# Local layers: a tile's output product in the free columns of the values' bank, ahead of the values' projection

## The chip, the cores and the metric

One Trainium2 chip, all 8 of its cores, one launch. A core has five engines with queues of their own: TensorE (PE, matmuls into PSUM, its weight loads shown apart as PEld), VectorE (DVE), ScalarE (ACT), GpSimd (POOL) and SyncE (SP, which here issues DMAs). The engines meet only through semaphores. PSUM is eight banks of 512 float32 columns on 128 partitions. The metric is the device time in microseconds (us) of the slowest core.

## The reference

Four sequences of 1,024 tokens of 128 numbers pass two blocks. Each block normalises x, runs two branches on it and adds both to x. The last branch, which the change touches, is six local attention layers, each with a gated feed-forward part behind it (`shift_tokens` replaces the second half of a token's numbers by those of the token before):

```
for i in range(DEPTH):                                   # 6
    x = attn_layer(shift_tokens(x), Wqkv[i], q_scale[i], k_scale[i], Wo[i]) + x
    x = ffn_layer(shift_tokens(x), ln_g[i], ln_b[i], W1[i], b1[i], W2[i], b2[i]) + x
# attn_layer: 16 heads of 64, queries of a window of 32 look at 64 keys
    q, k, v = split(x @ Wqkv); l2norm and rotary turn of q and k
    return concat(softmax(8 * q @ k.T) @ v) @ Wo         # 1024 -> 128, the output product
# ffn_layer: a, gate = split(layernorm(x) @ W1 + b1)     # 128 -> 2 x 341
    return a * gelu(gate) @ W2 + b2
```

Everything is float32. The other branches (a banded attention with chosen and global keys, a small mixture of experts, an attention with a learned bias) come earlier and are not touched.

## The kernel before

Each core owns half of one sequence. For the local layers it keeps five tiles of 128 tokens in SBUF, `XF`, and `windowed_layers` runs 6 layers x 5 tiles = 30 tiles, T = 0 to 29, over them. A tile has four items, one for each group of four heads (`NG = 4`), so there are 120 items n.

The order of work is written out by hand as one software pipeline over rounds i. A table of offsets says in which round a stage runs: item n has its query and key projection (`QK`) in round n, its values' projection (`V`) in round n + 4, its scores in n + 7, its weighing of the values (`WEIGH`) in n + 9. Tile T has its output product (`Y`) in round 4T + 13, the token shift in 4T + 14, the gate half of the feed-forward widening (`GATE`) and its GELU in 4T + 17, the other half (`UP`) in 4T + 18, and the narrowing (`Y2`) in 4T + 18. So of four rounds one holds the gate of tile T - 1 and the output product of tile T. Each engine runs its stages of a round in a fixed order of its own, and queues are strictly in order.

On PE, a round of that kind is: gate(T - 1), score, turn_qk, turn_p, project, values, y(T), weigh. The next begins with score and then up(T - 1).

- `values` (L424): one 128x256 product into `psV[:, 0:256]`. The upper half of that bank is unused. ACT copies it out in `evacuate_v` (L564), the last thing of ACT's round.
- `y` (L480): eight 128x128 products summed into `py`, which is `psF[:, 0:128]`. The bank `psF` is shared by the turned x, the shifted tokens, the turned normed tokens, the gate and the up product. So y(T) waits for the semaphore `gelu` (ACT has read the gate of tile T - 1 out of `psF`), and up(T - 1) waits for `x1_full` (DVE has read y(T) out of it).
- `add_y` (L723): DVE adds y to x. In DVE's round it stands behind `sums` (L702), which waits for ACT's exponentials (L589), and ahead of `rotate`.
- `gelu` (L613 to L618): ACT loads the GELU table, runs three activations (L615), loads the old table again. In ACT's round it stands ahead of the exponentials, and score of the next round (L443, L447) waits for those.
- `next_weights` (L354 to L362): ACT issues the DMAs of the weights of a later layer, six of them for the feed-forward part at four places, in the queue just ahead of a gelu.

An fp32 product shows as two matmul records in the profile, so y is 16 of them. The records are in source lines of this kernel:

Of the kernel before, what the change touches and what calls it, by code (L numbers as in the profile page):

```python
# [32 lines left out]
P = 128  # L33
B, N, D = 4, 1024, 128
# [231 lines left out]
def windowed_layers(nc, XF, ident, w):  # L266
# [13 lines left out]
    with ExitStack() as ctx:  # L280
# [39 lines left out]
        psQK, psV, psT, psF = (m.ps("ps" + n, [P, 512]) for n in "QK V T F".split())  # L320
        psS, psO = m.ps("psS", [P, 2, 512]), m.ps("psO", [P, 2, 512])

        px, py, pshift, pfnT, pgate = psF[:, 0:P], psF[:, 0:P], psF[:, 0:D // 2], psF[:, 0:P], psF
        py2 = psO[:, 1, 3 * P:4 * P]
        pprT = psO[:, 0, P:3 * P].rearrange("p (c r) -> p c r", c=2)

# [67 lines left out]
        def _(pe):  # L394
# [24 lines left out]
            def values(n):  # L419

                T, u, t, b = place(n)
                if n:
                    pe.wait_ge(s["v_sb"], n)
                pe.matmul(psV[:, 0:GW], xsT[:, WIN + t * P:WIN + (t + 1) * P], wqkv[:, b, u, 2 * GW:3 * GW],  # L424
                          start=True, stop=True).then_inc(s["v_full"], 1)

# [47 lines left out]
            def y(T):  # L474
                ffn_there(pe, T)
                pe.wait_ge(s["oT_sb"], NG * (T + 1))
                if T:
                    pe.wait_ge(s["gelu"], T)
                for c in range(INNER // P):
                    mm = pe.matmul(py, oT[:, T % 2, c, :], wo[:, T // WT % 2, c, :], start=(c == 0),  # L480
                                   stop=(c == INNER // P - 1))
                mm.then_inc(s["y"], 1)
# [26 lines left out]

            def up(T):  # L510
                pe.wait_ge(s["gelu"], T + 1)
                pe.wait_ge(s["x1_full"], min((T * NG + UP - Y) // NG + 1, tiles))
                widen(T, 0).then_inc(s["up"], 1)

            def y2(T):
# [7 lines left out]
            for i in rounds:  # L523
                if is_tile(i - GATE):
                    gate((i - GATE) // NG)
                if is_item(i - SCORE):
                    score(i - SCORE)
                if is_tile(i - UP):
                    up((i - UP) // NG)
                if is_item(i - TURN_QK):  # L530
                    turn_qk(i - TURN_QK)
                if is_item(i - TURN_P):
                    turn_p(i - TURN_P)
                if is_tile(i - TURN_N):
                    turn_normed((i - TURN_N) // NG)
                if is_item(i - QK):
                    project(i - QK)
                if is_tile(i - SHIFT):
                    shift_tokens((i - SHIFT) // NG)
                if is_tile(i - Y2):  # L540
                    y2((i - Y2) // NG)
                if is_tile(i - X):
                    turn_x((i - X) // NG)
                if is_item(i - V):
                    values(i - V)
                if is_tile(i - Y):
                    y((i - Y) // NG)
                if is_item(i - WEIGH):
                    weigh(i - WEIGH)

        @block.scalar
        def _(act):
# [5 lines left out]

            def evacuate_v(n):
                act.wait_ge(s["v_full"], n + 1)  # L560
                if n >= VR:
                    act.wait_ge(s["pv"], n - VR + 1)
                    shifted_values_there(act, n - VR + NG)
                act.activation(v[:, n % VR], psV[:, 0:GW], ACT.Copy).then_inc(s["v_sb"], 1)  # L564
# [88 lines left out]
        def _(dve):  # L653
# [62 lines left out]

            def add_y(T):
                dve.wait_ge(s["y"], T + 1)
                if T >= 2:
                    dve.wait_ge(s["shifted"], T - 1)  # L720
                if T >= 3:
                    dve.wait_ge(s["x1b"], T - 2)
                dve.tensor_tensor(x1[:, T % 3], py, XF[:, T % WT], ALU.add).then_inc(s["x1_full"], 1)  # L723
# [1711 lines left out]
```

## Time and profile before

| | |
|---|---|
| time, median of 3 runs | 1444.27 us (1444.11 to 1522.4) |
| the profiled execution | 1446.02 us, of which the span of its slowest core is 1444.2 us |
| spans of cores 0 to 7 | 1431.6, 1438.9, 1443.9, 1441.4, 1427.6, 1444.2, 1435.2, 1443.8 us |
| core shown | 5 (the slowest) |
| local layers on core 5 | about 819 to 1437 us |

The rows of the trace are of core 5. Every time is in us from the start of the span, and "idle before" is the time an engine stood still before a group, with the work whose end released it. An engine's busy time includes the drain of the last matmul, so two neighbouring matmul groups overlap a little.

### The profile page before, as it was taken

How to read it: one execution, taken by the hardware profiler on the slowest of the kernel's cores; microseconds unless marked ns; L12 is line 12 of the kernel's file. 1: busy time of each engine (PE TensorE's matmuls, PEld its weight loads, DVE VectorE, ACT ScalarE, POOL GpSimd, SP SyncE). 2: the span in 40 equal slices, each digit the busy share in tenths (PEclk: the TensorE clock that was granted, in tenths of full speed). 3: DMA queues.
4: the chain of work that ended last, by engine and by line, in shares of the span. 5: the costliest groups of instructions: out<-in, count | busy, mean ns of one | idle time of the engine just before them, and what ended most of it. 6: DMA issues, size and time to landing. Idle time of an engine off the chain costs nothing. (4 is left out here: it accounts for less than half of the span.)

```text
span 1444.2 us, 43269 instructions; the slowest of 8 cores (1427.6 to 1444.2 us)
## 1 busy us (share of the span) xinstructions
PE 1130.7 (78%) x16917; PEld 792.8 (55%) x16917; DVE 982.9 (68%) x2489; ACT 763.7 (53%) x1823; POOL 542.0 (38%) x907
## 2 busy tenths in 40 slices
PE   3616664759998670399999389999989999999985
PEld 1414543535665540156666146776767777767764
DVE  4148776766775076278887279786877878878851
ACT  1112222226666300167776057787876778878862
POOL 2122221011111102000000078786776778878850
PEclk9867677869999685679999589999999999999995
DMA  7133000000000000432120511212211122121100
GB/s 210 38 82 63 1 1 1 3 18 4 5 4 5 20 0 8 108 100 86 67 89 24 183 31 32 75 32 59 80 60 49 57 60 76 33 64 29 32 28 10
DMA packets 50773, 69.53 MB, mean 48 GB/s; under 512 B 12608, under 2 KB 42826, under 8 KB 49500
## 3 DMA queue, kind: packets, MB, share of 16 engines
q1 hardware_dynamic: 45004, 53.82, 13.2%
q10 hardware_dynamic: 5568, 12.95, 3.0%
q8 instruction: 136, 2.23, 0.7%
q14 instruction: 65, 0.53, 0.1%
HBM read 46.58 MB, written 4.13 MB: 35 GB/s over the span
## 5 line engine op out<-in xcount | busy, mean ns | idle before, releaser
L805 POOL TENSOR_TENSOR w_turned<-w_tc,w_tsn 128x512 f32<-128x512 f32 x120 | 152.7, 1272 | 22.2 <-DVE w_tsn L680 22.0
L416 PE MATMUL w_psQK<-w_wqkv,w_xsT 128*128 128x512 f32 x240 | 129.4, 622 | 9.8 <-DVE w_tsn L680 9.0
L1382 ACT ACTIVATE a_prT<-a_psE 128x512 f32<-128x512 f32 (+1 forms) x192 | 100.9, 578 | 63.8 <-PE a_psE L1225 62.6
L589 ACT ACTIVATE w_pr<-w_psS,w_nmax 128x64 f32<-128x64 f32 x480 | 111.7, 315 | 43.1 <-DVE w_nmax L695 41.3
L833 POOL TENSOR_TENSOR w_qk<-w_turned,w_rn 128x512 f32<-128x512 f32 x120 | 128.1, 1067 | 8.5 <-POOL w_rn L820 0.8
L1653 DVE CUSTOM_DVE_ANT_0 c_z<-c_ps,c_bt 128x1024 f32<-128x1024 f32 x80 | 97.1, 1215 | 13.1 <-DMA c_bt<-bias 12.9
L1627 ACT ACTIVATE c_pr<-c_z,c_nmax 128x1024 f32<-128x1024 f32 x80 | 91.3, 1141 | 24.8 <-DVE c_nmax L1653 24.6
L702 DVE TENSOR_REDUCE w_zs<-w_pr 128x4 f32<-128x256 f32 x120 | 49.2, 410 | 68.6 <-ACT w_pr L589 68.6
L557 ACT ACTIVATE w_sq<-w_psQK 128x512 f32<-128x512 f32 x120 | 72.1, 601 | 38.1 <-PE w_psQK L416 36.9
L1570 PEld LDWEIGHTS c_ps<-ident,c_pr 128*128 128x128 f32 x640 | 72.2, 146 | 35.8 <-issue 32.4
L1570 PE MATMUL c_ps<-ident,c_pr 128*128 128x128 f32 x640 | 91.8, 289 | 0.0
L677 DVE TENSOR_TENSOR w_tc<-w_psQK,w_rot 128x512 f32<-128x512 f32 x120 | 81.8, 682 | 14.7 <-ACT w_sq L557 14.0
L680 DVE TENSOR_TENSOR w_tsn<-w_psQK,w_rot 128x256 f32<-128x256 f32 x240 | 89.4, 414 | 0.0
L788 POOL MEMSET w_qkT<- 128x512 f32 x1 | 0.5, 524 | 231.7 <-POOLq L74 231.7
L825 POOL TENSOR_TENSOR w_pr<-w_pr,w_rz 128x256 f32<-128x256 f32 x120 | 73.4, 612 | 31.2 <-DVE w_rz L709 31.2
L1428 DVE TENSOR_REDUCE a_nmax<-a_psS 128x1 f32<-128x384 f32 (+1 forms) x128 | 63.8, 519 | 25.5 <-PE a_psS L1225 23.8
L433 PE MATMUL w_psT<-ident,w_qk 128*128 128x128 f32 x480 | 77.9, 285 | 2.4 <-ACT w_qkT L580 2.4
L480 PE MATMUL w_psF<-w_wo,w_oT 128*128 128x128 f32 x480 | 65.1, 294 | 17.0 <-ACT w_gl L615 17.0
L688 DVE TENSOR_REDUCE w_ss<-w_sq 128x8 f32<-128x512 f32 x120 | 78.5, 654 | 0.0
L597 ACT ACTIVATE w_oT<-w_psO 128x256 f32<-128x256 f32 x120 | 47.0, 392 | 58.6 <-PE w_psO L470 58.4
L1660 DVE COPY c_prT<-c_ps 128x512 f32<-128x512 f32 x80 | 55.3, 692 | 28.6 <-PE c_ps L1570 28.6
L480 PEld LDWEIGHTS w_psF<-w_wo,w_oT 128*128 128x128 f32 x480 | 62.0, 208 | 22.4 <-issue 19.8
(350 smaller groups left out, 2978.9 us busy)
## 6 DMA issues: line engine op xcount, KB each, us to landing
c_bt<-bias SPq DMA_DIRECT2D x16, 768.0 KB
w_vs<-w_v SPq DMA_DIRECT2D x120, 96.0 KB, 2.1
w_wqkv<-Wqkv_dram ACTq DMA_DIRECT2D x4, 1536.0 KB
w_wqkv<-Wqkv_dram SPq DMA_DIRECT2D x2, 1536.0 KB
w_vs<-w_v SPq DMA_DIRECT2D x96, 32.0 KB, 1.9
V<-x_dram SPq DMA_DIRECT2D x4, 512.0 KB, 6.7
ln_w1T<-e_w1T_dram SPq DMA_DIRECT2D x1, 2048.0 KB
ln_w<-e_w_dram SPq DMA_DIRECT2D x1, 2048.0 KB
```

Of the source, the lines that this page charges most:

```text
L416: pe.matmul(psQK[:], xsT[:, WIN + t * P:WIN + (t + 1) * P], wqkv[:, b, u, 0:2 * GW], start=True, stop=True)\
L480: mm = pe.matmul(py, oT[:, T % 2, c, :], wo[:, T // WT % 2, c, :], start=(c == 0), stop=(c == INNER // P - 1))
L589: e = act.activation(pr[:, n % PR, c, keys], psS[:, c, keys], ACT.Exp, bias=nmax[:, n % 2, c, f:f + 1])
L677: dve.tensor_tensor(tc[:, n % 2], qkv, table[:, :, :, 0, :].broadcast_to([P, 2, GH, WD]), ALU.mult)
L680: r = dve.tensor_tensor(tsn[:, n % 2, :, :, a], qkv[:, :, :, z], table[:, :, :, 1, a].broadcast_to([P, 2, GH, 32]), ALU.mult)
L688: dve.tensor_reduce(ss[:, n // 2 % 2, n % 2], sq[:, n % 2], AX.X, ALU.add).then_inc(s["norms"], 1)
L805: pool.tensor_tensor(turned[:, n % 3], tc[:, n % 2].rearrange(flat), tsn[:, n % 2].rearrange(flat), ALU.add)\
L833: pool.tensor_tensor(qk[:, n % 2].rearrange("p (g d) -> p g d", d=WD), turned[:, n % 3].rearrange("p (g d) -> p g d", d=WD), rn[:, n // 2 ...
L1382: act.activation(prT[:, j % 2, u, 0:width], psE[n % BANKS][:, 0:width], ACT.Exp).then_inc(s["probs"], 1)
L1570: mm = pe.transpose(psT[k][:, j * P:(j + 1) * P], pr[:, n % RING, c:c + P], ident[:])
L1627: act.activation(pr[:, i % RING], z[:, i % 2], ACT.Exp, bias=nmax[:, i % 2:i % 2 + 1], scale=-1.0)\
L1653: dve.tensor_tensor_reduce(z[:, i % 2], psS(i), bt[:, h % 2, c:c + N], -1.0, 3.0e38, ALU.add, ALU.min, nmax[:, i % 2:i % 2 + 1]).then_inc( ...
```

## The change

The output product goes into columns 256 to 383 of the values' bank, and in PE's round it stands ahead of the values' projection instead of behind it. The waits follow: y(T) waits no longer for the gelu but for the values' last evacuation, which stood ahead of values anyway; up(T - 1) waits no longer for `x1_full`; and since a bank must not be written by PE while another engine reads it, `add_y` now waits for the values of that round, and both the evacuation of those values on ACT and the next values on PE wait for `x1_full`.

```diff
--- before.py
+++ after.py
@@ -320,7 +320,8 @@
         psQK, psV, psT, psF = (m.ps("ps" + n, [P, 512]) for n in "QK V T F".split())
         psS, psO = m.ps("psS", [P, 2, 512]), m.ps("psO", [P, 2, 512])
 
-        px, py, pshift, pfnT, pgate = psF[:, 0:P], psF[:, 0:P], psF[:, 0:D // 2], psF[:, 0:P], psF
+        px, pshift, pfnT, pgate = psF[:, 0:P], psF[:, 0:D // 2], psF[:, 0:P], psF
+        py = psV[:, GW:GW + D]
         py2 = psO[:, 1, 3 * P:4 * P]
         pprT = psO[:, 0, P:3 * P].rearrange("p (c r) -> p c r", c=2)
 
@@ -421,6 +422,8 @@
                 T, u, t, b = place(n)
                 if n:
                     pe.wait_ge(s["v_sb"], n)
+                if is_tile(n + V - Y - 1):
+                    pe.wait_ge(s["x1_full"], (n + V - Y - 1) // NG + 1)
                 pe.matmul(psV[:, 0:GW], xsT[:, WIN + t * P:WIN + (t + 1) * P], wqkv[:, b, u, 2 * GW:3 * GW],
                           start=True, stop=True).then_inc(s["v_full"], 1)
 
@@ -474,8 +477,7 @@
             def y(T):
                 ffn_there(pe, T)
                 pe.wait_ge(s["oT_sb"], NG * (T + 1))
-                if T:
-                    pe.wait_ge(s["gelu"], T)
+                pe.wait_ge(s["v_sb"], min(NG * T + Y - V, items))
                 for c in range(INNER // P):
                     mm = pe.matmul(py, oT[:, T % 2, c, :], wo[:, T // WT % 2, c, :], start=(c == 0),
                                    stop=(c == INNER // P - 1))
@@ -509,7 +511,6 @@
 
             def up(T):
                 pe.wait_ge(s["gelu"], T + 1)
-                pe.wait_ge(s["x1_full"], min((T * NG + UP - Y) // NG + 1, tiles))
                 widen(T, 0).then_inc(s["up"], 1)
 
             def y2(T):
@@ -541,10 +542,10 @@
                     y2((i - Y2) // NG)
                 if is_tile(i - X):
                     turn_x((i - X) // NG)
+                if is_tile(i - Y):
+                    y((i - Y) // NG)
                 if is_item(i - V):
                     values(i - V)
-                if is_tile(i - Y):
-                    y((i - Y) // NG)
                 if is_item(i - WEIGH):
                     weigh(i - WEIGH)
 
@@ -558,6 +559,8 @@
 
             def evacuate_v(n):
                 act.wait_ge(s["v_full"], n + 1)
+                if is_tile(n + V - Y):
+                    act.wait_ge(s["x1_full"], (n + V - Y) // NG + 1)
                 if n >= VR:
                     act.wait_ge(s["pv"], n - VR + 1)
                     shifted_values_there(act, n - VR + NG)
@@ -716,6 +719,8 @@
 
             def add_y(T):
                 dve.wait_ge(s["y"], T + 1)
+
+                dve.wait_ge(s["v_full"], min(NG * T + Y - V + 1, items))
                 if T >= 2:
                     dve.wait_ge(s["shifted"], T - 1)
                 if T >= 3:
```

The order of PE in the round that holds gate and output product, before. `w_` marks the local layers. Semaphores are reused from earlier stages and print under an older name: `ln0_w12_ps` is v_sb (values evacuated), `m_met` is oT_sb, `m_rejected` is x1_full, `ln0_w12` is rotated.

```order
L458 MATMUL w_psO<-ident,w_pr 128x128 [waits m_met,m_rstd]
L458 MATMUL w_psO<-ident,w_pr 128x128
L416 MATMUL w_psQK<-w_wqkv,w_xsT 128x512 [waits ln0_w12]
L424 MATMUL w_psV<-w_wqkv,w_xsT 128x256 [waits ln0_w12_ps]
L480 MATMUL w_psF<-w_wo,w_oT 128x128 [waits w_gelu,m_met]
L480 MATMUL w_psF<-w_wo,w_oT 128x128 x7
L470 MATMUL w_psO<-w_prT,w_vs 64x32 [waits w_vs4,m_normed]
```

The same place with the change:

```order
L461 MATMUL w_psO<-ident,w_pr 128x128 [waits m_met,m_rstd]
L461 MATMUL w_psO<-ident,w_pr 128x128
L417 MATMUL w_psQK<-w_wqkv,w_xsT 128x512 [waits ln0_w12]
L482 MATMUL w_psV<-w_wo,w_oT 128x128 [waits ln0_w12_ps,m_met]
L482 MATMUL w_psV<-w_wo,w_oT 128x128 x7
L427 MATMUL w_psV<-w_wqkv,w_xsT 128x256 [waits ln0_w12_ps]
L473 MATMUL w_psO<-w_prT,w_vs 64x32 [waits w_vs4,m_normed]
```

The two rows of the output product stand ahead of the values' row, and their wait for the gelu is gone.

The start of PE's next round, with the up product, before and with the change:

```order
L443 MATMUL w_psS<-w_masks,w_identb 128x128 [waits m_stats,m_oT]
L443 MATMUL w_psS<-w_masks,w_identb 128x128
L447 MATMUL w_psS<-w_qkT 32x64 x16
L502 MATMUL w_psF<-w_fnT,w_w 128x128 [waits m_rejected,w_gelu]
L502 MATMUL w_psF<-w_fnT,w_w 128x128
L502 MATMUL w_psF<-w_fnT,w_w 85x128
```

```order
L446 MATMUL w_psS<-w_masks,w_identb 128x128 [waits m_stats,m_oT]
L446 MATMUL w_psS<-w_masks,w_identb 128x128
L450 MATMUL w_psS<-w_qkT 32x64 x16
L504 MATMUL w_psF<-w_fnT,w_w 128x128 [waits w_gelu]
L504 MATMUL w_psF<-w_fnT,w_w 128x128
L504 MATMUL w_psF<-w_fnT,w_w 85x128
```

The up product has lost its wait for `x1_full`; its wait for the gelu stays.

ACT in the round of gate and output product, before and with the change (`ln0_table_ps` is v_full, `m_limit` is pv):

```order
L613 ACT_TABLE_LOAD [waits w_hidden,w_gate]
L615 ACTIVATE w_gl<-w_psF,w_b 128x128 x2
L615 ACTIVATE w_gl<-w_psF,w_b 85x128
L618 ACT_TABLE_LOAD
L589 ACTIVATE w_pr<-w_psS,w_nmax 128x64 [waits m_shift,m_y]
L589 ACTIVATE w_pr<-w_psS,w_nmax 128x64 x3
L557 ACTIVATE w_sq<-w_psQK 128x512 [waits ln0_b12_ps,ln0_hidden]
L575 ACTIVATE w_guess<-w_logs 128x16 [waits m_pool_pv,ln0_written]
L580 ACTIVATE w_qkT<-w_psT 128x4x128 [waits m_oT_ps]
L597 ACTIVATE w_oT<-w_psO 128x256 [waits m_counted,m_limit]
L564 ACTIVATE w_v<-w_psV 128x256 [waits w_vs7,m_limit,ln0_table_ps]
```

```order
L616 ACT_TABLE_LOAD [waits w_hidden,w_gate]
L618 ACTIVATE w_gl<-w_psF,w_b 128x128 x2
L618 ACTIVATE w_gl<-w_psF,w_b 85x128
L621 ACT_TABLE_LOAD
L592 ACTIVATE w_pr<-w_psS,w_nmax 128x64 [waits m_shift,m_y]
L592 ACTIVATE w_pr<-w_psS,w_nmax 128x64 x3
L558 ACTIVATE w_sq<-w_psQK 128x512 [waits ln0_b12_ps,ln0_hidden]
L578 ACTIVATE w_guess<-w_logs 128x16 [waits m_pool_pv,ln0_written]
L583 ACTIVATE w_qkT<-w_psT 128x4x128 [waits m_oT_ps]
L600 ACTIVATE w_oT<-w_psO 128x256 [waits m_counted,m_limit]
L567 ACTIVATE w_v<-w_psV 128x256 [waits m_limit,w_vs7,m_rejected,ln0_table_ps]
```

The evacuation of the values, last of the round, has one wait more, for `x1_full`. Nothing changes place.

## Rows read from the trace of the kernel before

**Rows 1.** Windows: window, length, busy of PE, PEld, DVE, ACT, POOL, PEclk, DMA share, GB/s.

```profile
1200.00:1300.00 100.00, 96.40 (x1814) 72.61 (x1813) 82.20 (x229) 78.59 (x230) 77.86 (x131) 1.00 0.20 59
```

**Rows 2.** Waits from 850 to 1437: total us, times, longest us.

```profile
PE w_psF L480 <- ACT w_gl L615: 17.0, 8, 3.8
ACT w_logs L569 <- issue: 12.5, 4, 4.0
```

**Rows 3.** Timeline of PE, an undisturbed tile: start, duration, work.

```profile
1199.37 1.95 PE L480 MATMUL w_psF<-w_wo,w_oT 128*128 128x128 f32 x16
...
1217.50 0.59 PE L424 MATMUL w_psV<-w_wqkv,w_xsT 128*128 128x256 f32 x2
1217.93 1.95 PE L480 MATMUL w_psF<-w_wo,w_oT 128*128 128x128 f32 x16
...
1220.41 0.29 PE L443 MATMUL w_psS<-w_masks,w_identb 128*128 128x128 bf16 x2
```

**Rows 4.** Timelines of ACT and of DVE, the same round.

```profile
1216.83 0.87 ACT L615 ACTIVATE w_gl<-w_psF,w_b 128x128 f32<-128x128 f32 x3
...
1219.01 0.94 ACT L589 ACTIVATE w_pr<-w_psS,w_nmax 128x64 f32<-128x64 f32 x4
...
1221.14 0.43 ACT L564 ACTIVATE w_v<-w_psV 128x256 f32<-128x256 f32 x1
...
1219.98 0.42 DVE L702 TENSOR_REDUCE w_zs<-w_pr 128x4 f32<-128x256 f32 x1 [2.05 <-ACT w_pr L589]
1220.32 0.28 DVE L723 TENSOR_TENSOR w_x<-w_psF,XNW 128x128 f32<-128x128 f32 x1
```

**Rows 5.** Timeline of PE, output products around the loads of weights.

```profile
925.32 2.02 PE L480 MATMUL w_psF<-w_wo,w_oT 128*128 128x128 f32 x16 [0.47 <-ACT w_gl L615]
...
983.89 3.15 PE L480 MATMUL w_psF<-w_wo,w_oT 128*128 128x128 f32 x16 [3.20 <-ACT w_gl L615]
1003.95 1.95 PE L480 MATMUL w_psF<-w_wo,w_oT 128*128 128x128 f32 x16
...
1080.91 3.75 PE L480 MATMUL w_psF<-w_wo,w_oT 128*128 128x128 f32 x16 [3.81 <-ACT w_gl L615]
1103.54 1.95 PE L480 MATMUL w_psF<-w_wo,w_oT 128*128 128x128 f32 x16
...
1179.31 3.55 PE L480 MATMUL w_psF<-w_wo,w_oT 128*128 128x128 f32 x16 [2.25 <-ACT w_gl L615]
...
1275.43 2.02 PE L480 MATMUL w_psF<-w_wo,w_oT 128*128 128x128 f32 x16 [2.54 <-ACT w_gl L615]
```

**Rows 6.** Timelines of ACT and PE, the transition at 1275.

```profile
1276.60 0.93 ACT L589 ACTIVATE w_pr<-w_psS,w_nmax 128x64 f32<-128x64 f32 x4
...
1277.98 0.29 PE L443 MATMUL w_psS<-w_masks,w_identb 128*128 128x128 bf16 x2
```

**Rows 7.** Windows around the transition at 1080, columns as in Rows 1.

```profile
1080.00:1082.00 2.00, 1.09 (x5) 1.12 (x6) 0.00 (x0) 1.98 (x4) 0.00 (x0) 0.53 0.04 10
...
1088.00:1090.00 2.00, 2.00 (x8) 1.59 (x7) 1.36 (x6) 0.10 (x1) 0.00 (x0) 0.50 0.07 21
1090.00:1092.00 2.00, 2.00 (x12) 1.52 (x11) 1.15 (x5) 1.08 (x2) 0.86 (x3) 0.91 0.00 0
```

**Rows 8.** Timelines of PE and ACT, the last tiles.

```profile
1385.39 2.02 PE L480 MATMUL w_psF<-w_wo,w_oT 128*128 128x128 f32 x16 [0.97 <-ACT w_gl L615]
...
1401.69 2.02 PE L480 MATMUL w_psF<-w_wo,w_oT 128*128 128x128 f32 x16 [1.47 <-ACT w_gl L615]
...
1418.88 3.75 PE L480 MATMUL w_psF<-w_wo,w_oT 128*128 128x128 f32 x16 [2.34 <-ACT w_gl L615]
1423.12 1.62 PE L502 MATMUL w_psF<-w_fnT,w_w 128*128 128x128 f32 x6 [0.47 <-DVE w_x L723]
...
1415.04 0.38 ACT L597 ACTIVATE w_oT<-w_psO 128x256 f32<-128x256 f32 x1 [2.47 <-PE w_psO L470]
...
1416.57 1.28 ACT L613 ACT_TABLE_LOAD   x1 [1.15 <-PE w_psF L502]
```

## The prediction

> **What bounds the kernel now.** I went from the page to the windows, then to the waits, then to the timelines of PE, ACT and DVE around single output products. The change touches only the local layers, so only they are priced. In 100 us of their middle PE is busy for 96.40 us at full clock, while DVE has 82.20 and ACT 78.59 [rows 1]. In an undisturbed tile the values' products start at 1217.50, y follows at 1217.93, and the next round's score starts at 1220.41, with no idle time of PE between them [rows 3]. The previous y is at 1199.37, so such a tile takes 18.56 us. What PE executes in it is the same before and after, so the reader should expect nothing there. The wait that is removed shows in few tiles: PE waits for the gelu before y 8 times in all, 17.0 us, at most 3.8 us at once [rows 2]. Four of them follow the places where ACT issues the DMAs of later weights, which keep its next work back by 12.5 us in four times [rows 2]; three are in the last tiles, where PE has too little work to cover a gelu; one, of 0.47 us, is at 925 [rows 5, 8].
>
> **The ordinary tiles (22 of 30): nothing.** y may now start at 1217.50 instead of 1217.93, and the values' products follow it. Both together still end where they ended, and the weighing behind them too. The gelu of this round ends at 1216.83 + 0.87 = 1217.70, 0.23 us before y starts, so it held nothing back [rows 3, 4]. ACT's evacuation of the values now waits for `x1_full`. The add ends at 1220.32 + 0.28 = 1220.60, the evacuation starts at 1221.14: 0.54 us of slack [rows 4]. The add in turn waits for the values' products as well, but it stands behind the sums, which wait for the exponentials until 1219.98, and the sums run into 1220.32. y and values together end at about 1217.50 + 1.88 + 0.59 = 1219.97. (1.88 is y's 1.95 without the drain, 1.88 + 0.60 for the weighing being the 2.48 from 1217.93 to 1220.41.) So the add is not later. The wait that moved from up to the next values has even more room: they come a whole round later. The extra waits fall on ACT and DVE, which have 18 to 21% of their time free [rows 1].
>
> One small price no row shows: the first weight load of the values now hides behind a y matmul (1.88 / 16 = 0.12 us) instead of behind one of the projection. It can cost nothing, or at most the 0.07 us by which the y groups that start from a standstill are longer (2.02 against 1.95) [rows 3, 5], 0 to 2.1 us over 30 tiles. The groups in mid-stream are nearest, so I take 0.02 us, **0.6 us slower** in all.
>
> **The tiles that wait (7): 0.4 us each.** Removing the wait does not give its length back. ACT is late as a whole there, and PE's next round starts with a score that needs ACT's exponentials, which stand behind the gelu. From the end of a gelu to the end of the exponentials it takes 1219.01 + 0.94 - 1217.70 = 2.25 us [rows 4]. In the transition at 1275 PE starts y at 1275.43, and the score at 1277.98; the exponentials had ended at 1276.60 + 0.93 = 1277.53 [rows 5, 6]. With the change y, values and weighing are over by then, and the score can start about 0.05 us behind the exponentials, at 1277.58. That is a gain of 0.40 us out of a wait of 2.54: the rest becomes a wait of PE ahead of score. What is late next is the rotation on DVE, which stands behind the sums and the add; the projection of the next round needs it, and it moves forward with them. Seven such tiles (925, 983, 1080, 1179, 1275, 1385, 1401) give **2.8 us**. The bounds are 0 and, if the whole wait came back, 17.0 - 2.34 = 14.7 us [rows 2, 8].
>
> **PE's clock around the transitions.** After three of the four longer pauses the rows show PE at 1.2 GHz: the granted clock is 0.53 and 0.50 of full from 1080 to 1090, and 0.91 in 1090 to 1092 [rows 7], and y takes 3.15, 3.75 and 3.55 us instead of 1.95. From these y to the next it takes 20.06, 22.63 and 20.06 us instead of 18.56, that is 1.50 + 4.07 + 1.50 = 7.1 us [rows 5]. The pause of 2.54 us at 1275 lowered nothing while one of 2.25 us at 1179 did, so length alone does not decide [rows 5]. With the change the pauses move from ahead of y to ahead of score and are 0.4 us shorter. I take it that one of the two short low stretches falls away: **1.5 us**. The bounds are a gain of 7.1 and a loss of the same size.
>
> The Trainium skill ("TensorE: Matmul & The Clock Gate", Terms) puts the penalty of a slow clock at the throttled time times one minus the clock's share. By that page the low stretch of some 10 us at 1080 [rows 7] would cost an estimated 5 us, where the tiles show 4.07; with all stretches scaled so, the 7.1 us would be 8.7. The measured step decides.
>
> **The last tile: 3.3 us.** There PE's queue is nearly empty and the chain is one of latencies: gate(28), gelu(28), y(29), add, up(28), and so on to the end. The input of y(29) is ready at 1415.04 + 0.38 = 1415.42, and the gate has been executed when ACT loads its table, at 1416.57 [rows 8]. So y(29) can start at about 1416.2 (the matmuls of the gate drain 0.35 us longer) instead of 1418.88, beside the gelu. At the low clock of this stretch its matmuls take 3.75 us less a drain of 0.25, until 1419.7, and up(28) follows at 1419.8, since it no longer waits for the add. It started at 1423.12 [rows 8]: 3.3 us earlier, and everything behind it is a chain. The lower bound is 0, if something else holds up(28); the upper one is the wait and y together, 2.34 + 3.75 = 6.1 us.
>
> **The sum.** 2.8 + 1.5 + 3.3 - 0.6 = 7.0 us less. Against the profiled execution that is 1446.02 - 7.0 = 1439.0 us. The median of the runs lies 1.75 us below that execution, so the forecast is **1437.3 us**. Cores 2, 5 and 7 are within 0.4 us of each other, so no single core hides the gain, but the slowest of the three is the one that counts.
>
> **Rivals.**
>
> - *The low clock goes altogether.* The shorter pauses stay above what lowers it. For it: at 1275 it stayed. Against: three of four fell. Gain 2.8 + 7.1 + 3.3 - 0.6 = 12.6 us, time 1431.7. Chance 0.14.
> - *The wait only changes its place.* In the last tile up(28) still stands behind something (the slow y, or the chain through `hidden`), and nothing changes in the clock. Then 2.8 - 0.6 = 2.2 us, time 1442.1. For it: in the other tiles the wait is in fact handed on to score. Chance 0.15.
> - *The shared bank ties the engines together.* ACT, the values and the add now take turns on one bank. If the add comes later than 1221.14, ACT's evacuation is late, and behind it in ACT's queue are the next exponentials. The price is what the add is late: for 0.3 us in each of 30 tiles 9 us, less the 7.0, time 1446. Against it: 0.54 us of slack in rows 4. Chance 0.04. The Trainium skill ("PSUM — Partial Sum Buffer", on bank collisions) says that no two engines may touch one bank and quadrant at once, whatever the columns. That speaks against sharing a bank, and by it the turns cannot be avoided; the slack in the trace is what they have to fit into.
> - *Slower by the clock.* The pause now stands ahead of score and of the whole chain of a round, where a slow PE delays DVE and ACT as well. If all four transitions paid as the one at 1080 did, 4 x 4.07 = 16.3 us instead of 7.1: 9.2 us more, less 2.8 and 3.3, plus 0.6, is 3.7 us slower, 1448.0. It decides from two long low stretches more than now. Chance 0.06.
>
> The forecast keeps 0.61.
>
> **The numbers.** The forecast's own range is 1434 to 1440. To hold 8 of 10 the range takes in most of the two nearest rivals: **1431 to 1442.5**. About what a measurement of this kernel can tell from no change is 2%, 28.9 us; none of the cases reaches it, so 0.01 faster, 0.98 within, 0.01 slower.
>
> **What would show it.** In the profile after: no wait of the output product for the gelu, and in its place a wait of score for the exponentials, shorter by 0.4 us each. Undisturbed tiles stay at 18.56 us. No wait of L567 (the values' evacuation) for the add. The last y starts about 2.7 us and the last but one up 3.3 us earlier against its gate's neighbours. Low stretches of the clock at two of four transitions. The prediction is wrong if the tile's 18.56 us moves, or if the transitions take longer than before.

## The result and the profile after

The changed kernel takes **1437.57 us** (median of 11 runs, 1432.52 to 1506.96), the kernel before 1444.78 (median of 11, 1440.56 to 1522.4). The ratio is 0.994, with an interval of 0.9921 to 0.996: a small gain, outside its own uncertainty, inside the 2% that count as no change. Some executions of any of these kernels are disturbed and take longer (1506.96 and 1522.4 us here), and every ratio in this document is of undisturbed ones alone. The forecast was 1437.3. Its sum came out, but one term of it did not: around the transitions the clock fell more often after the change, where the forecast had it fall less often. The last tiles gave more than forecast. The sections below show both.

The profiled execution took 1436.9 us, 9.1 less than that of before. Its page, the line of the span and the line of the engines:

```profile
span 1435.0 us, 43324 instructions; the slowest of 8 cores (1418.1 to 1435.0 us)
...
PE 1120.4 (78%) x16917; PEld 783.6 (55%) x16917; DVE 983.0 (69%) x2489; ACT 764.7 (53%) x1823; POOL 541.9 (38%) x907
```

Not all of the 9.1 us belongs to the change. Measured on all eight cores and averaged, the spans fell by 10.4 us, 1438.3 to 1427.9. Of that, 3.6 us lie ahead of the first token shift of the local layers, in stages that the change doesn't touch (that shift stands at 871.7 us before, at 868.1 after, and between 865 and 869 in the other kernels below). Inside the local layers the gain is 6.8 us.

**An ordinary tile.** The waits of the local layers from 840 to 1430, columns as in Rows 2:

```profile
PE w_psS L446 <- ACT w_pr L592: 12.8, 6, 3.2
...
ACT w_logs L572 <- issue: 11.8, 4, 3.5
```

The wait of [rows 2] for the gelu is gone, and a wait of score for the exponentials stands in its place, 12.8 us in 6 times. The window that answers to [rows 1] (its clock of 0.98 comes from a low stretch behind the transition at 1274):

```profile
1200.00:1300.00 100.00, 97.00 (x1775) 72.34 (x1772) 82.05 (x232) 76.52 (x221) 77.73 (x132) 0.98 0.19 59
```

And one undisturbed tile, PE, then ACT and DVE, answering to [rows 3, 4]:

```profile
1195.78 1.95 PE L482 MATMUL w_psV<-w_wo,w_oT 128*128 128x128 f32 x16
...
1214.35 1.95 PE L482 MATMUL w_psV<-w_wo,w_oT 128*128 128x128 f32 x16
1216.13 0.60 PE L427 MATMUL w_psV<-w_wqkv,w_xsT 128*128 128x256 f32 x2
...
1213.67 0.88 ACT L618 ACTIVATE w_gl<-w_psF,w_b 128x128 f32<-128x128 f32 x3
...
1218.00 0.43 ACT L567 ACTIVATE w_v<-w_psV 128x256 f32<-128x256 f32 x1
...
1217.17 0.28 DVE L728 TENSOR_TENSOR w_x<-w_psV,XNW 128x128 f32<-128x128 f32 x1
```

From one output product to the next it takes 18.57 us, as before. The gelu ends at 1213.67 + 0.88 = 1214.55, 0.20 us after the output product has started: the two now run side by side, which the old bank forbade. The add ends at 1217.45, the evacuation of the values starts at 1218.00: 0.55 us of slack, where the forecast had read 0.54 before the change, and the trace has no wait of the evacuation for the add. The narrowest place of all is one of the last tiles, T = 27, with 0.08 us on each core.

**A transition**, that is a place where ACT issues the DMAs of later weights: PE and then ACT with its queue's own instructions (ACTq), answering to [rows 5, 6]:

```profile
978.96 1.95 PE L482 MATMUL w_psV<-w_wo,w_oT 128*128 128x128 f32 x16
980.75 0.60 PE L427 MATMUL w_psV<-w_wqkv,w_xsT 128*128 128x256 f32 x2
...
985.12 0.27 PE L446 MATMUL w_psS<-w_masks,w_identb 128*128 128x128 bf16 x2 [3.18 <-ACT w_pr L592]
...
985.84 1.65 PE L504 MATMUL w_psF<-w_fnT,w_w 128*128 128x128 f32 x6
...
976.65 2.03 ACTq L362 DMA_DIRECT2D w_w<-W_dram  x2
978.71 0.60 ACTq L362 DMA_DIRECT2D w_b<-b_dram  x1
979.34 0.45 ACTq L362 DMA_DIRECT2D w_ln<-ln_dram  x1
979.82 0.45 ACTq L363 DMA_DIRECT2D w_b<-b_dram  x1
980.32 0.22 ACT L572 ACTIVATE w_logs<-w_ssm 128x16 f32<-128x16 f32 x1 [3.48 <-issue]
980.55 1.28 ACT L616 ACT_TABLE_LOAD   x1
981.85 0.88 ACT L618 ACTIVATE w_gl<-w_psF,w_b 128x128 f32<-128x128 f32 x3
...
984.04 0.94 ACT L592 ACTIVATE w_pr<-w_psS,w_nmax 128x64 f32<-128x64 f32 x4
```

ACT is 3.48 us late because it issues DMAs one after the other. The output product and the values go on; then PE stands for 3.18 us until the exponentials are there, and starts 985.12 - 984.98 = 0.14 us behind them. The up product behind it takes 1.65 us instead of the 0.93 that it takes at full clock: it runs at 1.2 GHz. The windows there, columns as in Rows 1:

```profile
980.00:985.00 5.00, 1.94 (x43) 1.50 (x41) 0.00 (x0) 4.62 (x11) 1.27 (x2) 1.00 0.37 116
985.00:987.00 2.00, 1.88 (x39) 1.63 (x40) 1.99 (x6) 1.60 (x5) 0.97 (x5) 0.63 0.00 0
987.00:989.00 2.00, 2.00 (x10) 1.90 (x9) 1.28 (x5) 0.94 (x4) 0.93 (x1) 0.52 0.22 66
989.00:991.00 2.00, 2.00 (x13) 1.45 (x12) 1.46 (x6) 1.09 (x2) 0.92 (x3) 1.00 0.03 8
```

At full clock PE is busy for 1.94 us of five; behind the pause the granted clock is 0.63 and 0.52, and 1.00 again from 989. At the other three transitions of this core the clock falls too, with pauses of 3.18, 2.11 and 2.12 us. The third:

```profile
1178.81 0.27 PE L446 MATMUL w_psS<-w_masks,w_identb 128*128 128x128 bf16 x2 [2.11 <-ACT w_pr L592]
1179.39 1.05 PE L504 MATMUL w_psF<-w_fnT,w_w 128*128 128x128 f32 x6
```

**The last tiles**, PE and then ACT, answering to [rows 8], and the clock:

```profile
1411.77 1.65 PE L504 MATMUL w_psF<-w_fnT,w_w 128*128 128x128 f32 x6
1413.21 3.09 PE L482 MATMUL w_psV<-w_wo,w_oT 128*128 128x128 f32 x16
1416.14 0.83 PE L504 MATMUL w_psF<-w_fnT,w_w 128*128 128x128 f32 x6
...
1413.44 1.28 ACT L616 ACT_TABLE_LOAD   x1 [1.15 <-PE w_psF L504]
1414.74 0.88 ACT L618 ACTIVATE w_gl<-w_psF,w_b 128x128 f32<-128x128 f32 x3
...
1413.00:1415.00 2.00, 2.00 (x11) 2.00 (x11) 0.00 (x0) 1.54 (x2) 0.00 (x0) 0.50 0.04 8
1415.00:1417.00 2.00, 1.97 (x15) 1.74 (x14) 0.29 (x1) 1.90 (x4) 0.00 (x0) 0.85 0.00 0
1417.00:1420.00 3.00, 1.63 (x10) 1.33 (x10) 1.73 (x7) 0.00 (x0) 0.54 (x2) 1.00 0.00 0
```

Gate, output product and up now follow each other without a pause, and the gelu runs beside the output product. From the gate's start to the up product's it takes 4.37 us. Before, the output product waited 2.34 us, took 3.75, and the up product came at 1423.12. And the clock, at its lower level while the gate runs, rises while the output product runs. How long it then stays up differs between the cores, and that matters for the size of the gain: the part on the last tile, near the end, takes it up.

**Where the time came from.** The unit of the next table, and of most readings below, is a step: from the token shift of one tile to that of the next, on one core, read in the timeline of PE and averaged over the eight cores (the last step ends with the span).

| us | before | after | gain |
|---|---|---|---|
| an ordinary tile | 18.57 | 18.57 | 0 |
| transitions, steps 5, 10, 15, 20 | 22.27, 24.16, 21.28, 21.13 | 22.51, 22.65, 21.57, 21.36 | 0.75 |
| step 2 and its neighbour 3 | 19.14, 18.62 | 18.89, 18.43 | 0.44 |
| steps 26 and 27 | 17.68, 16.30 | 17.37, 15.97 | 0.64 |
| steps 28 and 29 | 18.80, 17.95 | 15.37, 17.04 | 4.34 |
| the steps around the transitions, 6, 9, 11, 16, 21 | 18.51, 18.18, 18.37, 18.50, 18.56 | 18.29, 18.57, 18.39, 18.38, 18.31 | 0.18 |
| the other steps together | | | 0.5 |
| all 30 steps | 566.6 | 559.8 | 6.8 |

So 5.0 us of the 6.8 come from the last four tiles and 1.85 from the 26 ahead of them, transitions and all. And the clock: of 32 transitions (four on each of eight cores) PE was at 1.2 GHz behind the pause in 17 before, and in 30 after. (Such a case is told by the first dense product behind the pause: before, an output product of clearly more than 2.02 us; after, an up product of more than the 0.93 it takes at full clock.)

Each of these figures comes from one execution. How much they move without a reason in the kernel can be read from kernels below that do the same work in a part. The four transition steps sum to 88.8 us before and to 89.5 in the kernel with the last tiles alone, whose transitions are those of before. A difference under about 0.7 us in that row says nothing, and its gain of 0.75 is hardly more.

### The profile page after: what moved, and what is told of

It is laid out like the page before. It is cut to its first block and busy times, and to the rows that moved or that the text cites. A ratio compares the mean times of both kernels' runs of the same rounds, so it can differ in the third digit from the quotient of the medians.

```text
span 1435.0 us, 43324 instructions; the slowest of 8 cores (1418.1 to 1435.0 us)
## 1 busy us (share of the span) xinstructions
PE 1120.4 (78%) x16917; PEld 783.6 (55%) x16917; DVE 983.0 (69%) x2489; ACT 764.7 (53%) x1823; POOL 541.9 (38%) x907
## 5 line engine op out<-in xcount | busy, mean ns | idle before, releaser
L417 PE MATMUL w_psQK<-w_wqkv,w_xsT 128*128 128x512 f32 x240 | 132.3, 635 | 9.8 <-DVE w_tsn L683 9.0
L1575 PE MATMUL c_ps<-ident,c_pr 128*128 128x128 f32 x640 | 88.9, 283 | 0.0
L473 PEld LDWEIGHTS w_psO<-w_prT,w_vs 64*64 64x64 f32 x1920 | 52.2, 134 | 44.5 <-issue 39.6
L427 PE MATMUL w_psV<-w_wqkv,w_xsT 128*128 128x256 f32 x240 | 72.1, 382 | 0.0
L583 ACT ACTIVATE w_qkT<-w_psT 128x512 f32<-128x512 f32 x120 | 72.1, 600 | 0.0
```

The lines of the kernel that those rows point to most:

```text
L417: pe.matmul(psQK[:], xsT[:, WIN + t * P:WIN + (t + 1) * P], wqkv[:, b, u, 0:2 * GW], start=True, stop=True)\
L1575: mm = pe.transpose(psT[k][:, j * P:(j + 1) * P], pr[:, n % RING, c:c + P], ident[:])
```

## The experiments

The theories. **A:** the gain is the last tiles; the rest gives little. **B:** order and bank only work together; the output product put earlier in its old bank loses. **C:** the transitions lose their time to ACT's issue of DMAs, and the wait for the gelu was only where it showed; with the issue gone, the change has nothing left there. **D:** after the change the clock falls because the pause now stands between two groups of small products, those of the weighing and those of score. The recorded expectations letter their theories and rivals anew in each run; outside them the letters are these four. A "trace gain" below is the difference of the summed 30 steps, average of eight cores.

### The last tiles alone, the first tiles alone

Cut from the edit, against the changed kernel:

```diff
-        py = psV[:, GW:GW + D]
+        new = lambda T: T >= 27            # the other kernel: T < 27
+        def py(T):
+            return psV[:, GW:GW + D] if new(T) else psF[:, 0:P]
...
-                if is_tile(i - Y):
+                if is_tile(i - Y) and new((i - Y) // NG):
                     y((i - Y) // NG)
                 if is_item(i - V):
                     values(i - V)
+                if is_tile(i - Y) and not new((i - Y) // NG):
+                    y((i - Y) // NG)
```

The waits are chosen by `new(T)` too.

> Only tiles 27 to 29 have the output product in the values' bank and ahead of the values; tiles 0 to 26 are as before. Theory A (the gain is made in the last tiles, where PE's latency counts, and the transitions give nothing because the slower clock takes back their 0.4 us): nearly the whole gain stays, 5.0 us of the 6.8 that the eight cores' traces show on average; time about 1440. Theory B (the gain is made in the transitions and the ordinary tiles): about 1.9 us, time about 1443.

> The counterpart: tiles 0 to 26 as in the changed kernel, 27 to 29 as before. Theory A: about 1.9 us less than before, time about 1443, and PE at 1.2 GHz after nearly all of the 32 transitions of the eight cores, as with the whole change (30 of 32), against 17 of 32 before. Theory B: the larger part of the 7 us, time about 1438. If the low clock has nothing to do with where the pause stands, 17 of 32 again.

Last tiles alone: 1439.48 us against 1442.2 of the kernel before beside it, ratio 0.9979 (0.996 to 0.9998). First tiles alone: 1441.09, ratio 1.0 (0.9981 to 1.0019). Traces: the last tiles alone gain 5.5 us in steps 26 to 29 and lose 0.6 in the steps ahead, where the kernel is that of before, 5.0 in all. The first alone gain 2.5, of which 1.8 are in steps 0 to 25 and 0.6 in the tail, where again nothing was changed. The two parts add to 7.4 against the 6.8 of the whole. Theory A stands by the traces: three tiles of thirty carry the larger part, and the gain on the other 27 is too small for the times to show. The times alone would not prove it: 0.21% and nothing, where the whole change has 0.6% (0.4 to 0.79).

With the first tiles alone the clock was low behind 31 of 32 transitions, with the last alone behind 22. So the two kernels with the old transitions have 17 and 22, and those with the new ones 30, 31 and (in the run that puts the wait of the up product back) 27. It is the change at the transitions that makes the clock fall more often, and the count moves by 5 of 32 or more between kernels with the same transitions.

### The order without the bank

```diff
+                if is_tile(i - Y):
+                    y((i - Y) // NG)
                 if is_item(i - V):
                     values(i - V)
-                if is_tile(i - Y):
-                    y((i - Y) // NG)
```

This is the kernel before with the output product ahead of the values, in its old bank and with its old waits.

> The kernel before with only the order changed on PE: the output product ahead of the values' projection, but still in the shared bank, with its wait for the gelu and up's wait for the add. Theory A (the wait for the gelu is the point, 0.23 us of slack in an ordinary tile): now the wait is 1217.70 + 0.15 against 1217.50, so each ordinary tile takes some 0.35 us longer, the last tiles gain nothing: 8 to 10 us slower than before, 1453. Theory C (the order alone makes the gain): as fast as the whole change, 1437.

It took 1452.7 us, ratio 1.0067 (1.0047 to 1.0087), by which it is 9.7 us slower. Its waits, and two of its ordinary tiles, on core 5:

```profile
PE w_psF L480 <- ACT w_gl L615: 22.7, 29, 3.7
...
1206.60 2.02 PE L480 MATMUL w_psF<-w_wo,w_oT 128*128 128x128 f32 x16 [0.18 <-ACT w_gl L615]
...
1225.49 2.02 PE L480 MATMUL w_psF<-w_wo,w_oT 128*128 128x128 f32 x16 [0.18 <-ACT w_gl L615]
```

All tiles but one now wait for the gelu, where 8 did in [rows 2], and the tile takes 18.89 us. In [rows 3, 4] the gelu had 0.23 us to spare against the old start of the output product; 0.43 us earlier it has less than none. Theory B stands: moved without its bank and with the waits that belong to it, the output product loses in every ordinary tile. The bank is what makes the order free.

Its clock bears on theory D. Here the pause stands ahead of the output product, as before the change, and is 2.7 to 4.5 us long. The clock was low behind 25 of the 32 transitions: all 16 of the first two places, where ACT is latest, and 9 of 16 of the others.

### The wait of the up product put back

```diff
             def up(T):
                 pe.wait_ge(s["gelu"], T + 1)
+                pe.wait_ge(s["x1_full"], min((T * NG + UP - Y) // NG + 1, tiles))
```

> The changed kernel with up's wait for the add kept. Theory A: in the last tile the add ends about 0.4 us behind the output product, so up starts up to 0.5 us later there, and in no other tile; last step and the one before together 0.5 us longer than with the whole change, time about 1438. Rival (the gain of the last tile comes from up no longer waiting, not from the output product): 3 us slower than the whole change, the step before the last near 18 us.

One profiled execution, 1433.97 us, of which only the trace is used. In it the tail (steps 26 to 29) takes 66.83 us instead of 65.74, 1.1 more, where half a microsecond was expected and the rival had 3; step 28 gives 0.42 of it and step 29 0.53. Step 28 alone moves by more than that with the clock. But cores whose clock was at full for the same time in the last two steps can be set side by side: with 6.8 to 7.0 us at full clock those steps take 33.1 to 33.2 us in the changed kernel and 34.3 to 34.4 here, and before the change, with 7.0 to 7.5 us, 36.4 to 37.0. So of a gain of some 3.5 us at like clock the dropped wait of the up product has 1.2, twice what was expected, and order and bank the rest.

### ACT's issue of DMAs taken away, with and without the change

```diff
+                l, r = divmod(n + 1, LN)
+                if r == 0 and 2 <= l + 1 < DEPTH:
+                    load_attention(sp, l + 1)
+                l, r = divmod(n + V - Y2 - WEIGHTS + NG, LN)
+                if r == 0 and 2 <= l + 1 < DEPTH:
+                    sp.wait_ge(s["x2_full"], l * WT)
+                    load_ffn(sp, l + 1)
...
-                next_weights(i)
```

SP's queue issues the DMAs of the next layer's weights, those of the attention part too, and ACT's loop none. One kernel is that of before with this edit, the other the changed one.

> The kernel before, with the DMAs of the later layers' weights issued by SyncE instead of ScalarE. Theory A (the four transitions cost time only because ACT issues these DMAs just ahead of a gelu): tiles 5, 10, 15 and 20 fall from 22.3, 24.2, 21.3 and 21.1 us to 18.6, in all about 15 us less: about 1427. Rival (the transitions wait for the weights' data or for the DMA queues): they stay, 1442.

> The changed kernel with the same move of the DMAs. Theory A: without late gelus no wait is left in the middle, so all that separates it from the kernel before with the same move is the last tiles, 5 us: about 1422, and the ratio of the two 0.9965. Theory B (the change helps in the middle): 7 us or more between them. No low clock in the middle of either.

Before with this edit: 1423.56 us, ratio 0.9822 (0.9762 to 0.9881). The changed kernel with it: 1421.24, ratio 0.981 (0.975 to 0.987). ACT at the transition near 978 in the first of them, on core 1, its slowest:

```profile
977.50 0.38 ACT L571 ACTIVATE w_v<-w_psV 128x256 f32<-128x256 f32 x1
977.77 0.22 ACT L576 ACTIVATE w_logs<-w_ssm 128x16 f32<-128x16 f32 x1
978.04 1.28 ACT L620 ACT_TABLE_LOAD   x1
```

and that core's waits for the gelu:

```profile
PE w_psF L487 <- ACT w_gl L622: 4.8, 3, 2.3
```

The logarithm follows the evacuation at once, where it stood 3.48 us late in the changed kernel and up to 4.0 us in [rows 2]. Of the eight waits of [rows 2] the three of the last tiles are left. Steps 5, 10, 15 and 20 fall to 17.95, 17.67, 17.80 and 17.77 us, and no transition of the 32 is at 1.2 GHz. Steps 5 to 25 take 385.85 us instead of 403.41, 17.6 less, where 15 had been expected. So the four transitions had cost the kernel before 17.6 us, the pauses, the low clock behind them and what DVE and ACT had to make up. Between the two kernels of this edit the change is worth 0.2 us in the steps 5 to 25 and 4.5 in the tail. The times of these two, four runs each, differ by only 2.3 us, which is why both were timed again below. Theory C stands. That the low clock goes together with the late ACT is shown; which share of the 17.6 us is the clock's and which the pauses' is not told apart by this edit.

### The time between filled with matmuls

```diff
                     y((i - Y) // NG)
+                    if (i - Y) // NG in (6, 11, 16, 21):
+                        for k in range(8):
+                            pe.matmul(psV[:, GW + D:512], ident[:], oT[:, (i - Y) // NG % 2, k, :], start=True, stop=True)
```

Eight products that nobody reads, in the values' bank behind the output product, at the four transitions alone.

> The changed kernel; at the four transitions PE executes eight more 128x128 products behind the output product, into the last unused columns of the values' bank (1.9 us of a pause of 2.1 to 3.4 us; nobody reads them). Theory A (half of what a transition still costs is the slow clock behind the pause): PE stays at 2.4 GHz behind it, the eight tiles around the transitions take 4.7 us less together, about 1433. Rival (PE is not what holds these tiles, the slow clock is harmless): nothing, 1437.5; if the fillers are late themselves, slower.

1434.54 us, ratio 0.9898 (0.984 to 0.9955) against the kernel before; in the traces 3.5 us less than the changed kernel, where 4.7 were expected. Core 0 at the third transition:

```profile
1161.94 1.95 PE L549 MATMUL w_psV<-w_oT,ident 128*128 128x128 f32 x16
...
1166.13 0.27 PE L446 MATMUL w_psS<-w_masks,w_identb 128*128 128x128 bf16 x2 [1.21 <-ACT w_pr L595]
...
1167.00:1169.00 2.00, 2.00 (x14) 1.33 (x13) 2.00 (x8) 1.35 (x7) 1.63 (x4) 1.00 0.14 31
```

With 1.95 us of extra work PE pauses for 1.21 us, and the clock stays at full: in 28 of 32 transitions, where the changed kernel had 2. The four that fell had pauses of 1.44 to 1.87 us, among the longest of this kernel. Here the low clock is priced with nothing else in the order changed. At steps 15 and 20 of this kernel, cores at full clock take 20.6 to 21.1 us and cores with a stretch at 1.2 GHz 22.4 to 23.0, so a short low stretch costs about 1.8 us. For 26 transitions fewer, 26 x 1.8 / 8 = 5.9 us were to be had, and 3.5 came. Part of the rest can be seen: at the last two transitions ACT was held for 3.44 and 3.48 us by its DMAs, where it was 2.56 and 2.59 in the changed kernel, 1.8 us in sum. What made the issue longer there isn't settled.

### Values ahead of the pause, behind the weighing

```diff
+                if is_tile(i - Y) and is_item(i - WEIGH):
+                    weigh(i - WEIGH)
                 if is_item(i - V):
                     values(i - V)
-                if is_item(i - WEIGH):
+                if not is_tile(i - Y) and is_item(i - WEIGH):
                     weigh(i - WEIGH)
```

In the rounds with an output product the weighing goes ahead of the values, so that the large products of the values stand right ahead of the pause.

> The changed kernel, but in the rounds with an output product PE executes output product, weighing, values instead of output product, values, weighing. The pause of a transition then follows the dense values' products; everything else of a round is the same work. Theory D (with the whole change the pause stands between two sparse groups, the 64x32 products of the weighing and the 64x64 products of the score, and that is why the clock falls in 30 of 32 transitions where it fell in 17 of 32 before): clearly fewer than 30 of 32 transitions at 1.2 GHz, the steps 5, 10, 15 and 20 on average 0.5 us shorter or more. Rival (only that the pause stands ahead of score counts): 30 of 32 again. Ordinary tiles stay at 18.57 us in either case.

Only its trace is used: two times, 1443.24 and 1502.19 us, are too few for a ratio. PE on core 5:

```profile
978.15 0.70 PE L427 MATMUL w_psV<-w_wqkv,w_xsT 128*128 128x256 f32 x2
981.32 0.27 PE L446 MATMUL w_psS<-w_masks,w_identb 128*128 128x128 bf16 x2 [2.47 <-ACT w_pr L594]
981.91 1.57 PE L504 MATMUL w_psF<-w_fnT,w_w 128*128 128x128 f32 x6
```

The values are now last before a pause of 2.47 us, and the clock falls all the same (the up product takes 1.57 us): 29 of 32 transitions are low, and their steps are 22.84, 22.57, 21.66 and 21.48 us, no shorter. Theory D falls: exchanging what stands immediately ahead of the pause made no difference. What is left is that the pause stands ahead of score, not ahead of the dense output product. That is not shown to be the cause either: with the order changed and the old bank the pause stood ahead of the output product, and the clock was low behind 25 of 32. Why the clock falls more often after the change stays open.

### What beats both

The last gelu needs no table load (the gelu table could stay loaded from the one before), and the kernel's last table load serves nothing.

```diff
-                act.preload_act_table_set("gelu_and_others")
+                if T < tiles - 1:
+                    act.preload_act_table_set("gelu_and_others")
...
-                act.preload_act_table_set("natural_log_exp_and_others")
+                if T < tiles - 2:
+                    act.preload_act_table_set("natural_log_exp_and_others")
```

That was put on top of the changed kernel with SP's issue, and then all three were timed again with more runs: before with SP's issue, the changed kernel with it, and that with the shorter tail.

> The changed kernel with the DMAs on SyncE, and in the last two tiles ScalarE keeps the GELU table instead of loading the old one and then the GELU one again (nothing behind it uses the old one). Theory A (the last tile is a chain of latencies, gate, table, gelu, up): the 1.28 us of one table load come off the end, 1.3 us less than with the DMAs alone, about 1421. Rival (something beside that chain holds the end): no change.

> The kernel before with the weights' DMAs on SyncE once more, beside the next two on one chip. It had 1423.6 us. Again 1423 to 1427.

> The changed kernel with the weights' DMAs on SyncE once more. The eight cores' traces gave 4.5 us between the two in the last tiles and 0.2 in the middle, the timed runs 2.3. Theory A: 4 to 5 us less than the kernel before with the same move. Rival (another stage or the start of the stage takes it back): 2 us or less.

> The same with the two table loads of ScalarE left out in the last tiles, once more since two of its four runs were disturbed. Theory A: 1.3 us less than the kernel next to it, the best version here, 1.7 to 1.9% below the kernel before.

| kernel | us | ratio to before |
|---|---|---|
| before, SP issues | 1425.0 | 0.9877 (0.9856 to 0.9897) |
| changed, SP issues | 1420.49 | 0.9848 (0.9825 to 0.9871) |
| changed, SP issues, table kept | 1419.39 | 0.9838 (0.9819 to 0.9856) |

The first trial of the table (four times between 1416.57 and 1496.92 us, median 1429.27) gave no ratio; its trace has step 29 at 15.74 us, the repeated one at 15.97, against 17.25 and 17.22 without. The last two tiles on core 5 of the best version:

```profile
1396.85 0.87 ACT L626 ACTIVATE w_gl<-w_psF,w_b 128x128 f32<-128x128 f32 x3 [7.39 <-PE w_psF L511]
...
1397.77 1.65 PE L511 MATMUL w_psF<-w_fnT,w_w 128*128 128x128 f32 x6 [0.96 <-ACT w_gl L626]
```

There is no table load ahead of the last gelu. The up product waits 0.96 us for it, in the changed kernel it was 2.25:

```profile
1425.22 1.65 PE L504 MATMUL w_psF<-w_fnT,w_w 128*128 128x128 f32 x6 [2.25 <-ACT w_gl L618]
```

That is 1.29 us, the load's own 1.28. By the ratios the shorter tail is worth 1.4 us, which by itself lies within their intervals. The change itself, once the DMAs are on SP, is worth 4.2 us by the ratios and 4.7 by the traces, 4.1 of these in steps 26 to 29.

Not tried: the output product in the values' bank but behind the values. It would have to wait for that round's evacuation, which stands on ACT behind work that itself needs the weighing.

## Why the prediction was right, and where it was wrong

**Ordinary tiles: right.** 18.57 us before and after, 0.55 us of slack ahead of the evacuation, no wait of it for the add.

**0.6 us for weight loads: wrong, and small.** The weight load of the values behind the output product was priced at 0.02 us a tile. The values' piece went from 0.59 to 0.60 us, and the tile stayed at 18.57: nothing.

**0.4 us a waiting tile: right in mechanism and nearly in size.** Where no clock disturbs the reading, the steps gave 0.25 + 0.19 (steps 2 and 3), 0.31 and 0.33 (steps 26 and 27). The wait was handed to score as forecast. PE restarts 0.14 us behind the exponentials, in all six of these waits on core 5, where the forecast had put 0.05: those 0.09 us are what 0.31 lacks of 0.40. At the transitions the pauses were shorter by 0.1 to 0.4 us (3.15, 3.56, 2.45 and 2.51 us before on average, 3.03, 3.16, 2.24 and 2.27 after). At like clock the step is shorter by as much: step 15 at full clock takes 20.3 to 20.4 us before (three cores) and 20.0 after (the only one).

**The clock, 1.5 us: wrong, and this is the step that failed.** The forecast was that one short low stretch of four falls away. Core 5 showed all four low after, and over the cores low transitions rose from 17 to 30 of 32. A short one costs about 1.5 us within the kernel before (20.3 to 20.4 against 21.7 to 22.0 at step 15), so 13 more of them over eight cores are 13 x 1.5 / 8 = 2.4 us of loss. Against it the long stretches became rarer: step 10 reached 26.0 us on one core before and took 22.1 to 23.4 after, its mean fell by 1.5. In all, PE was at its lower clock for 12.4 us a core before and for 14.5 after, between 880 and 1370. The balance of the four transition steps and the steps around them, order and clock together, is a gain of 0.75 + 0.18 = 0.9 us where 4 x 0.4 + 1.5 = 3.1 had been forecast. The mistake was to argue from the length of the pause. The forecast itself had seen that 2.54 us lowered nothing at 1275 while 2.25 did at 1179, and then still took a shorter pause for a safer one. Its rival "slower by the clock" came nearer, in that all four transitions of core 5 were low. But it priced each by the longest stretch, 4.07 us, where the new ones are short. The forecast's own signs of being wrong are partly there. It looked for low stretches at two of four transitions and found four. And it called itself wrong if the transitions took longer: steps 5, 15 and 20 did, by 0.2 to 0.3 us each, which is within what they move by themselves, and step 10 did not. Why the clock fell more often stays open.

The Trainium skill ("TensorE: Matmul & The Clock Gate", Terms) puts the penalty of a slow stretch at its length times one minus the clock's share. By the granted clocks of the window rows at 985 and 987 that is an estimated 2 x 0.37 + 2 x 0.48 = 1.7 us, near the 1.5 to 1.8 that the steps show: for a short stretch the page's estimate agrees, for the long one at 1080 it stood 1 us above the tiles' 4.07.

**The last tile, 3.3 us: right in mechanism, and right in size at like clock.** Steps 28 and 29 together fell by 4.3 us on average, which is 1 us more than forecast, and that 1 us is the clock's. Five cores of the changed kernel had 6.8 to 7.0 us at full clock in these two steps and took 33.1 to 33.2 us. Four cores before had 7.0 to 7.5 us at full clock and took 36.4 to 37.0: a gain of 3.5. The other three cores of the changed kernel, core 5 with its rows above among them, had 10.6 to 11.6 us at full clock and took 31.0 to 31.5. The forecast kept the low clock up to the end ([rows 8]: 3.75 us for the output product) and so had no term for that. Two small terms of it were off too: it let the output product start 0.35 us ahead of the end of the gate's group, where the rows show 1411.77 + 1.65 - 1413.21 = 0.21, and at the faster clock of core 5 the pieces behind it were shorter, 3.09 and 0.83 us instead of 3.75 and 1.62. The bound of 6.1 us held it all.

**The sum.** Forecast 2.8 + 1.5 + 3.3 - 0.6 = 7.0; the traces show 6.8, and the ratio of the times means 8.7 (5.8 to 11.4). That the sum agrees is luck, because the misses cancel: waiting tiles and clock of steps 0 to 27 were put at 4.3 and gave 2.5, the last tile was put at 3.3 and gave 4.3, the 0.6 wasn't there. Of the rivals, "the wait only changes its place" described the tiles up to 27 (2.2 us by it, 2.5 measured in steps 0 to 27) and missed the last ones. "The shared bank ties the engines together" fell with the 0.55 us of slack.

## What to carry to other kernels

Ask of every wait which engine is late as a whole, and what it did just before. Here the wait for the gelu pointed at ACT, and the timeline of ACT at six DMA issues; moving the product around that wait gave back 1.85 us in the first 26 tiles, moving the issues to SP's queue gave 17.6. A wait that is removed in the middle of a pipeline passes to the next consumer of the same late engine; at its end, where nothing else fills the time, it came back. Order and buffer belong together: test a reordering against its old buffer before crediting the order. And before a difference of a microsecond is put down to the change, look at how long each core's clock was at full in the stretch that is compared.

## What the runs showed of the hardware

- Pauses of 2.1 to 3.5 us ahead of score left PE at 1.2 GHz in 30 of 32 cases, pauses of 2.3 to 4.9 us ahead of the output product in 17 of 32, and in 22 and 25 of 32 in two other kernels. With filling matmuls and pauses of 0.9 to 1.9 us it was 4 of 32, without the late ACT none. Exchanging the work ahead of the pause made no difference (29 of 32).
- Six DMAs that ACT issues in its own stream hold its next instruction back by 2.6 to 3.5 us (the averages of the four places in the changed kernel). At the transition shown, the two of the weights `w_w` take 2.03 us, the small ones 0.45 to 0.60 each.
- A table load took 1.28 us and the gelu started 0.02 us behind it (1413.44 + 1.28 = 1414.72, 1414.74). The Trainium skill ("ScalarE: Activation LUTs", What ACT_TABLE_LOAD costs) has 1283 ns for the load, which the row confirms, and some 1380 ns of drain beside it, 2.66 us in all. Leaving one load out here gave 1.29 us, so by these rows the drain wasn't on the path.
- PE, DVE and ACT took turns on one bank at no cost here: with two products of PE in it, one read by DVE and then one by ACT, an ordinary tile stayed at 18.57 us, with 0.55 us of slack.
